# Four-layer cross-attention on eight cores: context and key weights ahead of the query in layer L0, another order of value splits, masks and x asked for by GpSimd

## The chip, the cores and the metric

One Trainium2 chip, one launch on its 8 cores. Each core computes one batch of eight; the cores exchange nothing. The metric is the device time of the slowest core in microseconds; the time of a kernel is the median of its runs.

## The reference

x is (8, 112, 512), the context (8, 375, 512), all float32. Four layers change x one after the other, each with cross-attention to the same context and a feed-forward part of 512 to 2048 to 512. The first, L0, is a perceiver layer: the keys and values come from context and x together, 375 + 112 rows.

```
h = concatenate([context, x])                 # 487 rows
q = x @ q_w + q_b                             # 16 heads of 32
k, v = h @ kv_w + kv_b
attn = softmax(where(mask, q . k / 32, -inf)) # the integer mask hides context rows; x is never hidden
y = attn @ v @ out_w + out_b + x
out = gelu(rmsnorm(y) * postnorm_w @ mlp_w1 + mlp_b1) @ mlp_w2 + mlp_b2 + x
```

L1 has two cross-attentions with 16 heads of 128 each and a learned bias row behind keys and values, L2 one attention with the boolean mask, and L3 is of L0's form.

## The kernel before, in words

**Units.** All weights are cut into units of 128 partitions x 2048 float32 (1 MiB, `WT` is 2048): ("q", g), ("k", g), ("v", g), ("o", g) for head group g (4 chunks of 128 columns), ("w1", m, u) and ("w2", m, u) for the feed-forward parts. L0 is group 0, L1 has groups 1 to 8, L2 is 9, L3 is 10. A ring of 12 slots in SBUF holds them (`place_units`); SP loads unit after unit in the order of `UNITS`, each in two halves with a semaphore each, and waits where a slot is still being read (lines 479 to 501).

**Exact products from two float32r halves.** Keys, values, out and fc2 multiply split operands: ScalarE copies a piece rounded to float32r (line 728, "hi"), VectorE subtracts that from the raw piece (line 869, "lo"), and TensorE adds three products hi hi, hi lo, lo hi (lines 540 to 542). The context is split the same way, with x transposed (`hT`, from `x_t`) behind it as columns 376 to 487. The query (line 587) and fc1 (line 669) multiply raw float32 weights: no split is needed, only the landing.

**One plan.** `make_plan` writes out by hand one list of items, and each of PE, ScalarE, VectorE and GpSimd walks it and does its own share of each item: ("split", unit, piece) is ScalarE's and VectorE's, ("keys", g, c) is 12 matmuls on TensorE and then the copies hi and lo of ScalarE and VectorE into `K`, ("values", g, t) is 12 matmuls for a tile of rows, ("scores", g, c, part) is six matmuls for two heads on TensorE (line 603) and on VectorE the mask added with the row's extreme (line 938), ("exps", ...) is ScalarE's (line 787), ("other queries", g) VectorE's split of query chunks 1 to 3 (line 923 and 869), ("norm", ...) VectorE's reciprocal and product (line 950), ("turn", ...) TensorE's transposes of the probabilities (line 615), ("resid", i) VectorE's sum of x and a bias row `brow` that GpSimd asked for (lines 518 and 522). An engine does its items strictly in the order of the plan, and waits on semaphores for what it needs; what stands later in the plan waits behind it. Scores of head pair n + 2 need the bank of pair n back; keys and values share two banks.

**The start.** SP asks for the query unit, the context in two halves, the key unit in two halves, then the integer mask (spread over 112 partitions), x, the boolean mask and two value bias rows (lines 494 to 498), then the units v, k of group 1, o, v of group 1 and so on. ScalarE asks for `x_t` and the vectors. TensorE warms up with 11 matmuls on the identity (`WARM`), does the query, keys (0,0) and (0,1), and then the attention of L0; `enter_wide(0, ...)` places the two splits of ("v", 0) behind the first and the second pair of exps. `wide_attention` goes on with turn(0,0,0). The item "masks" turns both masks into numbers to add and subtracts the value rows.

Of the kernel before, what the change touches and what calls it, by code (L numbers as in the profile page):

```python
# [21 lines left out]
I32 = mybir.dt.int32  # L22
U8 = mybir.dt.uint8
# [4 lines left out]
B, LQ, LC, D = 8, 112, 375, 512  # L28
P = 128
KC = D // P  # L30
# [4 lines left out]
WT = KC * GF  # L35
# [45 lines left out]
for _n, _k in VECTORS:  # L81
    COL[_n] = NV
    NV += _k


def make_plan():
# [13 lines left out]
    def put(*items):  # L100
        plan.extend(items)
# [4 lines left out]
    def split(unit, pieces=(0, 1)):  # L106
        put(*[("split", unit, i) for i in pieces])
# [79 lines left out]
    put(("warm", "start", 0), ("load", ("q", 0)))  # L187
# [3 lines left out]
    split(("k", 0))  # L191
    put(("prepare",), ("query", 0))
    put(("keys", 0, 0), ("masks",), ("keys", 0, 1))
    v_0, k_1, o_0, v_1 = both(("v", 0)), both(("k", 1)), both(("o", 0)), both(("v", 1))
    enter_wide(0, [v_0[0], ("keys", 0, 2)], [v_0[1]], [("values", 0, 0)], [("values", 0, 1), ("resid", 0)])
# [50 lines left out]
UNITS, SPLITS, LAST_READ = [], [], {}  # L246
for _item in PLAN:
    _u = _item[1] if _item[0] in ("split", "load") else unit_of(_item) if _item[0] in READS else None
    if _u is not None and _u not in UNITS:
        UNITS.append(_u)  # L250
    if _item[0] == "split" and _u not in SPLITS:
        SPLITS.append(_u)
    if _item[0] in READS:
        LAST_READ[_u] = _item
# [55 lines left out]
HOME, HIGH = place_units()  # L310
ARRIVAL, _count = {}, [0] * SLOTS
for _u in UNITS:
    _count[HOME[_u][0]] += 1
    ARRIVAL[_u] = _count[HOME[_u][0]]
# [22 lines left out]
WARM = {("start", 0): 11, ("norm", 7): 12, **{("norm", i): 4 for i in (0, 1, 2, 3, 4)}, **{("h", i): 3 for i in range(8)}}  # L337
# [16 lines left out]
def program(nc, ctx_d, xt_d, x_d, w_d, vec_d, rows_d, value_rows_d, mask_int_d, mask_bool_d, out_d):  # L354
    with ExitStack() as st:
# [3 lines left out]
        def sem(name):  # L359
            return st.enter_context(nc.semaphore(name))  # L360
# [40 lines left out]
        brow_in = [sem(f"bias_row_in{i}") for i in range(2)]  # L401
        vrow_in = [sem(f"value_bias_in{i}") for i in range(2)]
# [16 lines left out]
        def in_raw(unit, piece):  # L419

            return raw_in[HOME[unit][0]][piece], 16 * ARRIVAL[unit]
# [10 lines left out]
        def split_done(unit, piece=1):  # L432

            return w_split, 2 * SPLITS.index(unit) + piece + 1
# [43 lines left out]
        @block.sync  # L478
        def _(sp):
            for unit in UNITS:  # L480
                slot, old = HOME[unit]
                if old is not None:
                    sp.wait_ge(*slot_free(old))
                for piece, arrived in enumerate(raw_in[slot]):
                    if unit[0] == "ctx":
                        ks = slice(2 * piece, 2 * piece + 2)
                        rows = raw_of(unit)[:, 0:KC * LP].rearrange("p (k t) -> p k t", k=KC)
                        sp.dma_start(rows[:, ks, 0:LC], ctx_d[:, ks, :]).then_inc(arrived, 16)
                        continue
                    half = slice(piece * WT // 2, (piece + 1) * WT // 2)  # L490
                    sp.dma_start(raw_of(unit)[:, half], w_d[WEIGHTS.index(unit)][:, half]).then_inc(arrived, 16)
                if unit == ("k", 0):

                    sp.dma_start(mask_i[0:LQ, 0:LC].bitcast(I32), mask_int_d.broadcast_to([LQ, LC])).then_inc(mask_i_in, 16)
                    sp.dma_start(x[0:LQ, :], x_d).then_inc(x_in, 16)
                    sp.dma_start(prob[0:LQ, 7, :].bitcast(U8)[:, 0:LC], mask_bool_d.broadcast_to([LQ, LC])).then_inc(mask_b_in, 16)
                    sp.dma_start(value_rows[0:8, 0, :], value_rows_d[0]).then_inc(rows_in, 16)
                    sp.dma_start(value_rows[0:8, 1, :], value_rows_d[1]).then_inc(rows_in, 16)
# [6 lines left out]
        def _(pool):  # L505
# [6 lines left out]
                               pattern=[[-1, P]], channel_multiplier=1).then_inc(const, 1)  # L512
            for item in PLAN:
# [23 lines left out]
        def _(pe):  # L537
# [16 lines left out]
            def keys(item, g, c):  # L554
# [166 lines left out]
        def _(act):  # L721
# [144 lines left out]
        def _(dve):  # L866
# [13 lines left out]
            def prepare_masks(item):  # L880
# [3 lines left out]
                dve.tensor_scalar(mask_i[0:LQ, 0:LC], mask_i[0:LQ, 0:LC].bitcast(I32), 0.0, MASKED, ALU.is_equal, ALU.mult).then_inc(masks, 1)  # L884
                dve.wait_ge(mask_b_in, 16)
# [4 lines left out]
                dve.wait_ge(masks, 2)  # L890

            def split(item, unit, piece):
                n = 2 * SPLITS.index(unit) + piece + 1
                dve.wait_ge(w_hi, n)
                half = slice(piece * WT // 2, (piece + 1) * WT // 2)
# [134 lines left out]
            for item in PLAN:  # L1030
# [4 lines left out]
                elif item[0] == "masks":  # L1035
                    prepare_masks(item)
# [103 lines left out]
```

## Time and profile before

| | us |
|---|---|
| median of three runs (538.09 to 554.03) | 540.15 |
| the profiled execution | 539.09 |
| its span, slowest core (core 3) | 537.3 |
| TensorE busy in the span | 505.7 |
| VectorE, ScalarE busy | 309.8, 293.3 |
| weights asked for by SP | 152 DMAs of 512 KB |

The profile is of one execution. Its times count from the first instruction of a core; the last two microseconds or so between span and time lie around it. TensorE (PE, and its weight loads as PEld) is busy for 94% of the span, but that count follows a model of matmul ends. PEclk is the clock that TensorE was granted, as a share of 2.4 GHz: 0.50 is 1.2 GHz. A row of the timeline ends, in brackets, with the idle time before it and what ended it. ACT is ScalarE, DVE VectorE, POOL GpSimd.

### The profile page before, as it was taken

What the parts mean: (1) busy time and instruction counts of PE and PEld (TensorE: products, weight loads), DVE (VectorE), ACT (ScalarE), POOL (GpSimd) and SP (SyncE); (2) the same over time, 40 slices, a digit from 0 to 9 for tenths busy, and PEclk for the clock granted to TensorE, in tenths of its full rate; (3) what the DMA queues carried; (4) which work ended last, traced back from release to release, by engine and by line L of the source; (5) the groups of instructions that cost most, each with busy time, mean ns of one, the idle gap of its engine ahead of it and who ended that gap; (6) DMA issues with size and microseconds to landing.
All of it is one profiled execution on the core that took longest, in us unless ns stands there. A gap on an engine that the chain in (4) does not pass through costs nothing.

```text
span 537.3 us, 9073 instructions; the slowest of 8 cores (530.2 to 537.3 us)
## 1 busy us (share of the span) xinstructions
PE 505.7 (94%) x3358; PEld 434.3 (81%) x3358; DVE 309.8 (58%) x682; ACT 293.3 (55%) x638; POOL 14.5 (3%) x33
## 2 busy tenths in 40 slices
PE   6879999999989999999999999999998998899897
PEld 5647787988878999989989989888766797766795
DVE  1563862656465655765574656637568265378373
ACT  2344783646565565655465656646459365358471
POOL 0000000001000000010000000000000100000000
PEclk8877999999999999999999999999989999899999
DMA  8994407793060543554091726669970169701000
GB/s 195 291 286 165 157 7 277 228 318 146 16 222 0 158 157 117 197 184 150 0 271 44 229 85 181 212 195 263 356 232 9 34 211 300 275 29 51 2 1 18
DMA packets 24282, 84.21 MB, mean 157 GB/s; under 512 B 3088, under 2 KB 3968, under 8 KB 24240
## 3 DMA queue, kind: packets, MB, share of 16 engines
q1 hardware_dynamic: 22976, 81.17, 47.7%
q0 software_dynamic: 976, 2.08, 1.4%
q8 instruction: 29, 0.48, 0.4%
q10 hardware_dynamic: 288, 0.37, 0.2%
q14 instruction: 13, 0.11, 0.1%
HBM read 83.37 MB, written 0.23 MB: 156 GB/s over the span
## 4 chain that ended last, share of the span: by engine, by line
PE 68%; issue 16%; ACT 7%; DVE 6%; DMA 2%; SPq 0%; POOL 0%; POOLq 0%; DVEq 0%
PE bank L540 15%; PE bank L542 14%; PE bank L541 14%; PE bank L669 8%; PE bank L587 5%; PE bank L603 5%; PE bank L615 3%; PE bank L628 3%; DVE wsp L869 3%; DMA raw<-weights 2%; ACT wsp L728 2%; ACT prob L787 2%; PE bank L636 1%; ACT L724 1%; DVE K L870 0%
## 5 line engine op out<-in xcount | busy, mean ns | idle before, releaser
L869 DVE TENSOR_TENSOR wsp<-raw,wsp 128x1024 fp32r<-128x1024 f32 x98 | 117.8, 1224 | 45.4 <-ACT wsp L728 45.2
L728 ACT ACTIVATE wsp<-raw 128x1024 fp32r<-128x1024 f32 x98 | 100.8, 1057 | 16.0 <-PE bank L542 12.7
L540 PE MATMUL bank<-ctx,wsp 128*128 128x376 f32 (+1 forms) x176 | 65.5, 372 | 2.5 <-DVE wsp L869 2.5
L540 PE MATMUL bank<-wsp,ctx 128*128 128x512 f32 (+3 forms) x140 | 60.0, 428 | 4.1 <-DVE wsp L869 4.1
L541 PE MATMUL bank<-ctx,wsp 128*128 128x376 f32 (+1 forms) x176 | 61.6, 350 | 0.0
L542 PE MATMUL bank<-ctx,wsp 128*128 128x376 f32 (+1 forms) x176 | 61.1, 347 | 0.0
L669 PEld LDWEIGHTS bank<-hT,raw 128*128 128x128 f32 x512 | 58.8, 192 | 2.5 <-issue 1.6
L669 PE MATMUL bank<-hT,raw 128*128 128x112 f32 x512 | 59.1, 275 | 1.2 <-ACT hT L729 1.2
L542 PE MATMUL bank<-wsp,ctx 128*128 128x512 f32 (+3 forms) x140 | 57.4, 410 | 0.0
L541 PE MATMUL bank<-wsp,ctx 128*128 128x512 f32 (+3 forms) x140 | 57.3, 409 | 0.0
L728 ACT ACTIVATE V<-bank 128x512 f32<-128x512 f32 (+3 forms) x35 | 20.9, 598 | 65.8 <-PE bank L542 65.8
L603 PE MATMUL bank<-K,Q 32*112 32x488 f32 (+2 forms) x240 | 46.7, 381 | 4.0 <-issue 2.4
L587 PE MATMUL bank<-hT,raw 128*128 128x112 f32 x352 | 44.2, 286 | 3.6 <-DMA hT<-x_t 2.5
L587 PEld LDWEIGHTS bank<-hT,raw 128*128 128x128 f32 x352 | 42.9, 202 | 4.2 <-DMA hT<-x_t 2.7
L615 PE MATMUL bank<-ident,prob 112*128 112x112 f32 (+3 forms) x272 | 36.4, 263 | 3.8 <-DVE prob L950 2.8
L603 PEld LDWEIGHTS bank<-K,Q 32*112 32x112 f32 (+1 forms) x240 | 27.9, 174 | 14.2 <-issue 6.9
L540 PEld LDWEIGHTS bank<-ctx,wsp 128*128 128x128 f32 x176 | 33.9, 193 | 6.5 <-issue 5.3
L540 PEld LDWEIGHTS bank<-wsp,ctx 128*128 128x128 f32 (+3 forms) x140 | 27.2, 194 | 13.4 <-issue 4.1
L615 PEld LDWEIGHTS bank<-ident,prob 112*128 112x128 f32 (+3 forms) x272 | 29.5, 142 | 10.1 <-issue 5.4
L787 ACT ACTIVATE prob<-prob,low 112x488 f32<-112x488 f32 (+1 forms) x48 | 31.8, 670 | 8.4 <-DVE low L938 8.4
L870 DVE SCALAR_TENSOR_TENSOR K<-bank,vec,K 128x375 fp32r<-128x375 f32 (+2 forms) x44 | 27.5, 624 | 13.3 <-ACT K L729 13.3
L542 PEld LDWEIGHTS bank<-ctx,wsp 128*128 128x128 f32 x176 | 34.0, 193 | 1.3
(91 smaller groups left out, 759.5 us busy)
## 6 DMA issues: line engine op xcount, KB each, us to landing
raw<-weights SPq DMA_DIRECT2D x152, 512.0 KB, 6.7
brow<-bias_rows POOLq DMA_DIRECT2D x9, 224.0 KB, 6.8
raw<-ctx_t SPq DMA_DIRECT2D x2, 375.0 KB, 10.1
hT<-x_t ACTq DMA_DIRECT2D x1, 224.0 KB, 8.0
x<-x_rows SPq DMA_DIRECT2D x1, 224.0 KB, 14.3
out<-x SPq DMA_DIRECT2D x1, 224.0 KB, 2.4
mask_i<-mask_int SPq DMA_DIRECT2D x1, 164.1 KB, 14.3
vec<-vectors ACTq DMA_DIRECT2D x1, 138.0 KB, 9.2
```

Source lines behind the costliest of these rows:

```text
L540: pe.matmul(out, lhs(HI), rhs(HI), start=start, stop=False)
L541: pe.matmul(out, lhs(HI), rhs(LO), start=False, stop=False)
L542: return pe.matmul(out, lhs(LO), rhs(HI), start=False, stop=stop)
L587: last = pe.matmul(half_bank((T_B, Q_B), c), w[:, k, c * P:(c + 1) * P], hT[:, k, :], start=k == H_ORDER[0], stop=k == H_ORDER[-1])
L603: last = pe.matmul(S_B[S_USERS.index(user) % 2][0:LQ, 0:L.cols], Q[r, a, c * LQ:(c + 1) * LQ], K[r, slot, b, 0:L.cols], start=(a, b) == (H ...
L615: last = pe.transpose((T_B, Q_B)[n][0:m, t * LQ:(t + 1) * LQ], prob[0:LQ, score_row(g, SCORE[g, c] + j), t0:t0 + m], ident[0:LQ, 0:LQ])
L628: last = pe.matmul(PV_B[:, 0:LQ], V[0:m, g % 2, t, c * P:(c + 1) * P], PT[0:m, CHUNK[g, c] % 2, t * LQ:(t + 1) * LQ], start=t == 0, stop=t ...
L669: last = pe.matmul(b[:, c * LQ:(c + 1) * LQ], w[:, k, c * P:(c + 1) * P], hT[:, k, :], start=k == H_ORDER[0], stop=k == H_ORDER[-1])
L728: return act.activation(dst, src, ACT.Copy, scale=scale)
L787: act.activation(row, src, ACT.Exp, bias=low[0:LQ, n % 8:n % 8 + 1], scale=-1.0, accum_out=den[0:LQ, n % 8:n % 8 + 1]).then_inc(s_exp, 1)
L869: return dve.tensor_tensor(dst, src, hi.bitcast(F32), ALU.subtract)
L870: return dve.scalar_tensor_tensor(dst, src, bias, hi.bitcast(F32), ALU.add, ALU.subtract)
```

## The change

It alters the plan at the start and the loads of L0. The query unit is asked for behind the context and the key unit; the key unit comes in four quarters with a semaphore each, is split by quarters, and the keys' matmuls wait by quarter. The query item stands behind keys (0,0) and (0,1). The first split of v(0) stands ahead of the first exps, the second ahead of the second scores; the other query chunks ahead of the second exps; the item "masks" is cut in two, the integer mask ahead of keys (0,1), the rest behind norm (0,0,0). GpSimd asks for the integer mask right behind its constants, and, once the second context half has landed, for the boolean mask, the value rows and x, which SP no longer does. One more warm-up matmul.

```diff
+def pieces_of(unit):
+    return 4 if unit == ("k", 0) else 2
...
-    put(("warm", "start", 0), ("load", ("q", 0)))
+    put(("warm", "start", 0))
     split(("ctx", 0))
     put(("x_split", 0))
-    split(("k", 0))
-    put(("prepare",), ("query", 0))
-    put(("keys", 0, 0), ("masks",), ("keys", 0, 1))
+    split(("k", 0), range(pieces_of(("k", 0))))
+    put(("prepare",), ("load", ("q", 0)))
+    put(("keys", 0, 0), ("mask",), ("keys", 0, 1), ("query", 0))
     v_0, k_1, o_0, v_1 = both(("v", 0)), both(("k", 1)), both(("o", 0)), both(("v", 1))
-    enter_wide(0, [v_0[0], ("keys", 0, 2)], [v_0[1]], [("values", 0, 0)], [("values", 0, 1), ("resid", 0)])
+    put(*pair("scores", 0, 0), v_0[0], *pair("exps", 0, 0), ("keys", 0, 2), v_0[1])
+    put(*pair("scores", 0, 1), ("other queries", 0), *pair("exps", 0, 1), *pair("norm", 0, 0), ("other masks",), ("values", 0, 0))
+    put(*pair("scores", 0, 2), ("values", 0, 1), ("resid", 0))
...
-WARM = {("start", 0): 11, ("norm", 7): 12,
+WARM = {("start", 0): 12, ("norm", 7): 12,
...
         # SP
-                for piece, arrived in enumerate(raw_in[slot]):
+                for piece, arrived in enumerate(first_k_in if unit == ("k", 0) else raw_in[slot]):
...
-                    half = slice(piece * WT // 2, (piece + 1) * WT // 2)
+                    half = part_of(unit, piece)
                     sp.dma_start(raw_of(unit)[:, half], w_d[WEIGHTS.index(unit)][:, half]).then_inc(arrived, 16)
-                if unit == ("k", 0):
-                    sp.dma_start(mask_i ...), sp.dma_start(x ...), sp.dma_start(prob ...), sp.dma_start(value_rows ...) twice
...
         # GpSimd, behind the identity
+            pool.dma_start(mask_i[0:LQ, 0:LC].bitcast(I32), mask_int_d.broadcast_to([LQ, LC])).then_inc(mask_i_in, 16)
+            pool.wait_ge(*in_raw(("ctx", 0), 1))
+            pool.dma_start(prob[0:LQ, 7, :].bitcast(U8)[:, 0:LC], mask_bool_d.broadcast_to([LQ, LC])).then_inc(mask_b_in, 16)
+            pool.dma_start(value_rows[0:8, 0, :], value_rows_d[0]).then_inc(rows_in, 16)
+            pool.dma_start(value_rows[0:8, 1, :], value_rows_d[1]).then_inc(rows_in, 16)
+            pool.dma_start(x[0:LQ, :], x_d).then_inc(x_in, 16)
...
         # TensorE, keys
-                    pe.wait_ge(*split_done(("k", g), k // 2))
+                    pe.wait_ge(*split_done(("k", g), k * pieces_of(("k", g)) // KC))
...
         # ScalarE and VectorE, split
-                half = slice(piece * WT // 2, (piece + 1) * WT // 2)
+                half = part_of(unit, piece)
```

## Rows read from the trace of the kernel before

**Rows 1.** Cores: span and mean granted clock of three of the eight.
```profile
core 0: 535.1 us, clock 0.981
...
core 2: 530.9 us, clock 0.987
...
core 3: 537.3 us, clock 0.971
```

**Rows 2.** Line 615, 30 to 50 us, cores 0, 2, 3: duration ns min/median/max, first and last start.
```profile
L615 PE MATMUL bank<-ident,prob x8: 257/259/259, 45.7 to 46.4; 112*128 112x112 f32 x4, 112*120 112x112 f32 x2, 112*112 112x112 f32 x2
...
L615 PE MATMUL bank<-ident,prob x16: 258/259/261, 39.9 to 45.2; 112*128 112x112 f32 x8, 112*120 112x112 f32 x4, 112*112 112x112 f32 x4
...
L615 PE MATMUL bank<-ident,prob x8: 257/259/260, 46.2 to 46.9; 112*128 112x112 f32 x4, 112*120 112x112 f32 x2, 112*112 112x112 f32 x2
```

**Rows 3.** Timeline of core 3, the loads: start us, us, engine line op.
```profile
3.52 1.39 SPq L491 DMA_DIRECT2D raw<-weights  x2
...
10.25 6.03 PE L587 MATMUL bank<-hT,raw 128*128 128x112 f32 x30 [0.74 <-DMA raw<-weights]
...
16.32 1.06 ACT L728 ACTIVATE wsp<-raw 128x1024 fp32r<-128x1024 f32 x1 [2.29 <-DMA raw<-weights]
...
18.45 1.06 ACT L728 ACTIVATE wsp<-raw 128x1024 fp32r<-128x1024 f32 x1 [1.08 <-DMA raw<-weights]
...
19.54 1.22 DVE L869 TENSOR_TENSOR wsp<-raw,wsp 128x1024 fp32r<-128x1024 f32 x1 [0.91 <-ACT wsp L728]
```

**Rows 4.** Timeline of core 2, keys to values.
```profile
17.13 1.06 ACT L728 ACTIVATE wsp<-raw 128x1024 fp32r<-128x1024 f32 x1 [1.22 <-DMA raw<-weights]
...
23.69 0.91 PE L603 MATMUL bank<-K,Q 32*112 32x488 f32 x6
...
29.74 0.47 PE L540 MATMUL bank<-wsp,ctx 128*128 128x512 f32 x1 [1.44 <-DVE wsp L869]
...
34.58 0.50 PE L540 MATMUL bank<-wsp,ctx 128*128 128x512 f32 x1 [3.22 <-DVE wsp L869]
```

**Rows 5.** Timeline of core 3, TensorE: scores, a chunk of keys, a chunk of values.
```profile
25.83 0.92 PE L603 MATMUL bank<-K,Q 32*112 32x488 f32 x6
...
26.67 0.48 PE L540 MATMUL bank<-ctx,wsp 128*128 128x488 f32 x1
...
29.22 0.39 PE L542 MATMUL bank<-ctx,wsp 128*128 128x488 f32 x1
...
41.06 0.80 PE L540 MATMUL bank<-wsp,ctx 128*128 128x512 f32 x1
...
45.92 0.48 PE L542 MATMUL bank<-wsp,ctx 128*128 128x512 f32 x1
```

**Rows 6.** Window of core 1: each engine's busy us (count), then PEclk, DMA share, GB/s.
```profile
2.00:18.00 16.00, 12.45 (x58) 11.66 (x59) 3.77 (x6) 5.22 (x7) 0.00 (x0) 1.00 0.98 266
```

**Rows 7.** The page, part 5: the query's matmuls over the whole span.
```profile
L587 PE MATMUL bank<-hT,raw 128*128 128x112 f32 x352 | 44.2, 286 | 3.6 <-DMA hT<-x_t 2.5
```

**Rows 8.** Windows of core 3 (twice) and of core 2.
```profile
10.00:15.00 5.00, 4.75 (x22) 4.75 (x23) 2.35 (x3) 2.13 (x3) 0.00 (x0) 0.50 1.02 295
...
36.00:46.00 10.00, 9.28 (x24) 6.44 (x25) 5.61 (x18) 0.60 (x1) 0.00 (x0) 0.50 0.91 342
...
23.00:40.00 17.00, 12.34 (x59) 8.30 (x58) 11.83 (x31) 6.67 (x13) 0.00 (x0) 1.00 1.01 341
```

**Rows 9.** Core 3: an issue by GpSimd, and the landing of its two (tile brow).
```profile
20.36 0.69 POOL L518 DMA_DIRECT2D brow<-bias_rows  x1 [18.79 <-DMA x<-x_rows]
...
DMA to landing us min/median/max: 8.9/9.7/10.4
```

**Rows 10.** Timeline of core 3, VectorE: a score reduction, the split of a query chunk.
```profile
27.35 0.66 DVE L938 CUSTOM_DVE_ANT_0 prob<-bank,mask_i 112x488 f32<-112x488 f32 x1
...
36.58 0.21 DVE L923 CAST Q<-prob 128x112 fp32r<-128x112 f32 x1
...
36.83 0.27 DVE L869 TENSOR_TENSOR Q<-prob,Q 128x112 fp32r<-128x112 f32 x1
```

More of the change, by code:

```diff
@@ L244 @@
 READS = ("keys", "values", "query", "out", "fc1", "fc2")
-UNITS, SPLITS, LAST_READ = [], [], {}
+UNITS, SPLITS, SPLIT_AT, LAST_READ = [], [], {}, {}
 for _item in PLAN:
@@ L251 @@
     if _item[0] == "split" and _u not in SPLITS:
+        SPLIT_AT[_u] = sum(pieces_of(u) for u in SPLITS)
         SPLITS.append(_u)
@@ L312 @@
 for _u in UNITS:
-    _count[HOME[_u][0]] += 1
+    _count[HOME[_u][0]] += _u != ("k", 0)
     ARRIVAL[_u] = _count[HOME[_u][0]]
@@ L336 @@
         S_USERS.append(_item)
-WARM = {("start", 0): 11, ("norm", 7): 12, **{("norm", i): 4 for i in (0, 1, 2, 3, 4)}, **{("h", i): 3 for i in range(8)}}
+WARM = {("start", 0): 12, ("norm", 7): 12, **{("norm", i): 4 for i in (0, 1, 2, 3, 4)}, **{("h", i): 3 for i in range(8)}}
 T_USERS = [i for i in PLAN if i[0] in ("query", "turn")]
@@ L401, in program @@
         brow_in = [sem(f"bias_row_in{i}") for i in range(2)]
+        first_k_in = [sem(f"first_keys_in{i}") for i in range(4)]
         vrow_in = [sem(f"value_bias_in{i}") for i in range(2)]
@@ L419, in in_raw @@
         def in_raw(unit, piece):
+            if unit == ("k", 0):
+                return first_k_in[piece], 16
             return raw_in[HOME[unit][0]][piece], 16 * ARRIVAL[unit]
@@ L430, in slot_free, with split_done, part_of @@
             return read_done(LAST_READ[old]) if LAST_READ[old] else split_done(old)
-        def split_done(unit, piece=1):
-            return w_split, 2 * SPLITS.index(unit) + piece + 1
+        def split_done(unit, piece=None):
+            return w_split, SPLIT_AT[unit] + (pieces_of(unit) if piece is None else piece + 1)
+        def part_of(unit, piece):
+            width = WT // pieces_of(unit)
+            return slice(piece * width, (piece + 1) * width)
         def read_done(item):
@@ L489, in _ @@
                         continue
-                    half = slice(piece * WT // 2, (piece + 1) * WT // 2)
+                    half = part_of(unit, piece)
                     sp.dma_start(raw_of(unit)[:, half], w_d[WEIGHTS.index(unit)][:, half]).then_inc(arrived, 16)
-                if unit == ("k", 0):
[L494 to L498, printed above, removed]
             sp.wait_ge(added, len(ADDS))
@@ L878, in prepare, with prepare_mask @@
                 last.then_inc(prepared, 1)
-            def prepare_masks(item):
+            def prepare_mask(item):
                 dve.wait_ge(mask_clear, 4)
@@ L884, in prepare_masks, with prepare_other_masks @@
                 dve.tensor_scalar(mask_i[0:LQ, 0:LC], mask_i[0:LQ, 0:LC].bitcast(I32), 0.0, MASKED, ALU.is_equal, ALU.mult).then_inc(masks, 1)
+                dve.wait_ge(masks, 1)
+            def prepare_other_masks(item):
                 dve.wait_ge(mask_b_in, 16)
@@ L890, in prepare_masks @@
                 dve.wait_ge(masks, 2)
+                dve.wait_ge(prepared, 2)
             def split(item, unit, piece):
-                n = 2 * SPLITS.index(unit) + piece + 1
-                dve.wait_ge(w_hi, n)
-                half = slice(piece * WT // 2, (piece + 1) * WT // 2)
+                dve.wait_ge(w_hi, SPLIT_AT[unit] + piece + 1)
+                half = part_of(unit, piece)
                 if unit[0] == "ctx":
@@ L1034, in _ @@
                     prepare(item)
-                elif item[0] == "masks":
-                    prepare_masks(item)
+                elif item[0] == "mask":
+                    prepare_mask(item)
+                elif item[0] == "other masks":
+                    prepare_other_masks(item)
                 elif item[0] == "x_split":
```

## The prediction, made before the changed kernel was timed

> **What bounds the kernel now.** I read three views in this order: the cores, the time of one late landmark on several cores, and the timeline of the first 47 us. The program ends with its slowest core, and three of them end at 530.9, 535.1 and 537.3 us though they do the same work [rows 1]. The landmark is the first transpose of probabilities (the item turn(0,0,0)): it begins at 45.7 us on core 0, 39.9 on core 2, 46.2 on core 3 [rows 2]. Span less landmark is 489.4, 491.0 and 491.1 us. So what core 3 has over core 2 at the end (6.4 us) it had already at the landmark (6.3 us). From there the tail is about constant and TensorE has it; no later idle time absorbs an early gain. Whatever the change moves, it moves the landmark of the slowest core, and the time is landmark + 491.1 + 1.8 (the profiled execution took 539.09 us, its span 537.3).
>
> What fills the time up to the landmark on core 3 [rows 3]: the query's matmuls finish at 16.3 us in the shadow of loads; the two halves of the key weights land at 16.3 and 18.5; a half costs 1.06 us on ScalarE and 1.22 on VectorE before TensorE may use it, so keys can't start before 18.6. On core 2 the last half lands at 17.1, and scores start at 23.7 [rows 4]; on core 3 at 25.8 [rows 5]. After that there are two holes in TensorE: values(0,0) waits for the split of the first value half (1.4 us) and of the second (3.2 us on core 2) [rows 4], because ScalarE does the exps, and VectorE the score reductions, ahead of these splits. Behind such a hole the granted clock may fall.
>
> **Front: the loads.** The query weights (1.05 MB) leave the place ahead of context and keys. From 2 to 18 us the engines are full and core 1 moves 266 GB/s [rows 6], so the last piece of the key weights lands 1.05/266 = 3.9 us sooner if nothing takes the place. But the mask, x and value rows (0.17 + 0.23 + 0.04 + 0.03 = 0.47 MB), which stood behind the keys in SP's queue, are now asked for by GpSimd: the integer mask at once, the others when the context is in. No row shows two such queues next to the keys. Ends: they cost the keys nothing (0), or all their bytes go first, 0.47/266 = 1.8 us, and with the small pieces they could eat the whole gain (3.9). I take 1.8, since the keys still fly for several us after the context is in. Net -2.1 us: 15.0 on core 2, 16.3 on core 3. The page DMA: Bandwidth & Descriptors (Queues, rings and completion order) of the Trainium skill says that each DMA engine takes turns between the queue rows that have work; by that rule the transfers go beside the keys and the sum stays at 531.8, while strict order of asking would leave only the mask ahead, 0.6 us, and give 530.6.
>
> Quarters: after the last landing only half of 1.06 + 1.22 us remains, 1.25 with hand-overs, where 2.3 stood before, so 1.1 us less. Eight instructions instead of four add two fixed starts on each engine, in time in which both wait for data: nothing. SP loses five small issues: nothing, for it had asked for both key halves by 4.9 us [rows 3], long before they landed. One more warm-up matmul: nothing, TensorE is idle until the first key quarter.
>
> **Front: what is late next.** The query is no longer in the shadow. A chunk of keys is 12 matmuls, 2.7 us at 2.4 GHz (first to last 2.55 us) and some 5.2 at 1.2 GHz, going by the chunk of values at 41 to 46 us (4.86 first to last) [rows 5]. The query is 16 matmuls, which the profile has as 32 records: 44.2 us for eleven queries, 4.0 us each [rows 7]; at the low level 22 records took 4.75 us, so 6.9 for 32 [rows 8]. Its weights come 1.05 MB behind the keys, 3.9 us later at 20.2, and are wanted when keys(0,1) is done, about 21 to 22: just in time. From the last key landing to the first scores (call it S): 1.25 (split) + 1.0 (three matmuls, 0.7 to 1.3) + 3.5 for keys(0,1) (2.7 to 5.2, TensorE coming out of an idle stretch, where core 3 was granted 0.50 from 10 to 15 us [rows 8]) + 4.0 (query) = 9.75. Core 3: 16.3 + 9.75 = 26.1 (before 25.8); core 2: 24.8 (before 23.7). The first part of the change thus brings about nothing: the loads give 2.1, the quarters 1.1, and the query takes it back. If all goes well (no cost for the small transfers, all at 2.4 GHz) S is 14.5 + 1.25 + 0.7 + 2.7 + 4.0 = 23.2 on core 3; if TensorE stays low up to S, 16.3 + 1.25 + 1.3 + 5.2 + 6.9 = 31.0.
>
> The mask must be ready 1 us after S. It is asked for at 1.6 us; the two row transfers that GpSimd asks for in this trace land within 10.4 us [rows 9], so by 12: covered. x is asked for last, at about 14.5, lands by 25, and the bias row asked for behind it by 35.5; VectorE wants it at S + 13 = 39 (below: norm(0,0,0) done at S + 10.5, other masks 1.4, third scores 1.3). Covered with 3.6 us. If that cover goes, VectorE stands, with norm(0,0,1) queued behind (done at S + 14.7), for which TensorE waits at S + 17: landmark, then 0.8 of transposes, 0.9 of scores and 2.7 of values.
>
> **Behind S: the order.** Both value splits now stand ahead of the second scores. On core 2, at full clock throughout, S to landmark was 39.9 - 23.7 = 16.2 us [rows 2, 4]. Minus the two holes (4.65) leaves 11.6. New waits, worked out from S: score reductions to S + 2.2 (two of 0.66 [rows 10]), first value half split by S + 3.5, TensorE's keys(0,2) to S + 3.7, their two copies to S + 5.2, ScalarE's second value half to S + 5.5, VectorE's to S + 6.75. TensorE comes to that half at S + 5.95: waits 0.8. Then VectorE reduces the second scores to S + 8.0 and splits query chunk 1 (0.21 + 0.27 [rows 10]) to S + 8.5, TensorE stands ready at 8.15: waits 0.4. So 11.6 + 1.2 = 12.8 us. The exps come later, which hides nothing: norm(0,0,0) is done at S + 10.5, before its transpose. The other masks and the value rows (1.4 us of VectorE) stand behind that norm: covered until the second transpose at S + 17.
>
> Here is also the gain on the slow cores. Core 3 took 46.2 - 25.8 = 20.4 us, 4.2 more than core 2. Its clock stood at 0.50 from 36 to 46, behind its second hole, core 2's at 1.00 from 23 to 40 [rows 8]. With stalls of 0.8 and 0.4 instead of 1.4 and 3.2, I take it that the second low stretch does not come.
>
> **Sum.** Core 3: landmark 26.1 + 12.8 = 38.9, against 46.2, so 7.3 us less: span 530.0, time 531.8. Core 2: 37.6 (-2.3). By terms on core 3: S +0.3, holes and new waits -3.4, low clock -4.2. The median of the runs shown is 1.1 us above the profiled execution; I leave the forecast at 531.8 and let the range hold that.
>
> **Rivals.**
> A, the front pays too: S at 21.9 (17.13 - 3.9 + 1.25 + 0.7 + 2.7 + 4.0) as on core 2 for all cores, landmark 34.7, time 527.6. For it: core 1 was granted 1.00 from 2 to 18 us [rows 6]. Against: TensorE waits idle longer than before, and core 3 came out of its first waits at 0.50 [rows 8]. Chance 0.17.
> B, the clock stays low through keys and query: S = 31.0, landmark 43.8, time 536.7. For it: core 3's low stretch of 10 us; against it: work is unbroken from the first key quarter. 0.15.
> C, the keys land no sooner, as the small transfers eat the gap (the front then does not do what it says): S = 18.45 + 9.75 = 28.2, landmark 41.0, time 533.9. 0.05.
> D, the other side: the query on the path and a clock that does not come back until the landmark. S = 31.0, then the 11.6 us of work, at nearly half the speed, take some 20 and hide the new waits: landmark 51, time 543.9. It decides once the low clock outlasts S by 4.8 us (46.2 = 31.0 + 12.8 + half of 4.8). Against: between core 3's two low stretches its keys ran at full speed, 2.55 us a chunk [rows 5]. 0.04.
> E, VectorE's work holds up GpSimd's asking: if each of the four issues has to sit out two splits of 1.22 us, x and then the bias row land 9.8 us later, at 45; VectorE stands some 6 us, TensorE some 3.7: time 535.5. In the trace the issue at 20.36 beside a VectorE split took no longer than 0.69 us [rows 9]: 0.03. [...]
>
> **How the numbers follow.** Forecast 0.56, A 0.17, B 0.15, C 0.05, D 0.04, E 0.03. The forecast's own spread is 529.5 to 534.5. With A at the bottom and B at the top the range is 527 to 537.5; D and part of B's upper side stay out. Two per cent (about what a measurement of this kernel tells from no change) is 529.3 and 551.0 about the median. Faster by more: A and the forecast's lowest edge, 0.22. Slower by more: 0.02, D grown further. Within: 0.76.
>
> **What would show it.** Right: last key quarter split at 15 to 18 us, query matmuls behind keys(0,1), S at 24 to 26.5, waits of values(0,0) under 1 us, the landmark 12 to 13.5 us behind S on all cores, no clock of 0.50 behind S. Wrong: a landmark later than 42 on a core (then low clock or a late transfer), S below 23 (query or loads better than I think), or a tail much off 491 us.

## The result, and the profile after

The changed kernel takes 531.01 us (median of four runs, 530.26 to 531.6). Beside it the kernel before took 538.09 and 540.15. The ratio is 0.9859 (95% interval 0.9837 to 0.9880; the quotient of the plain means is 0.985), so it is 1.4% faster. In a later series it took 531.87 beside 538.05 for the kernel before: ratio 0.9883 (0.9859 to 0.9907). In some executions of the kernel before and of several variants a die runs at a lower clock far behind the code in question; times and ratios leave these out and where too few others were left no ratio is given, while the profiles of e3 and e7 are of such executions and are read up to the landmark alone.

The forecast was 531.8, range 527 to 537.5. The time came where it was put. What was misread is how small a difference can be measured: the interval is 0.2% wide on each side, and the 0.76 for "within 2%" stood for "no change that can be told".

The profiled execution took 531.6 us. Cores of after, as in [rows 1]: span and mean granted clock.

```profile
core 0: 527.1 us, clock 0.987
...
core 2: 527.4 us, clock 0.987
core 3: 529.6 us, clock 0.982
...
core 6: 527.9 us, clock 0.987
```

The landmark of [rows 2] is now line 629; the same view of cores 0, 2, 3 and 6, 25 to 50 us:

```profile
L629 PE MATMUL bank<-ident,prob x24: 258/259/315, 36.2 to 47.3; 112*128 112x112 f32 x12, 112*120 112x112 f32 x6, 112*112 112x112 f32 x6
...
L629 PE MATMUL bank<-ident,prob x24: 257/259/314, 38.1 to 49.3; 112*128 112x112 f32 x12, 112*120 112x112 f32 x6, 112*112 112x112 f32 x6
...
L629 PE MATMUL bank<-ident,prob x24: 257/259/316, 37.1 to 48.2; 112*128 112x112 f32 x12, 112*120 112x112 f32 x6, 112*112 112x112 f32 x6
...
L629 PE MATMUL bank<-ident,prob x24: 258/259/314, 38.5 to 49.7; 112*128 112x112 f32 x12, 112*120 112x112 f32 x6, 112*112 112x112 f32 x6
```

The landmark lies at 36.2 to 38.5 us on all eight cores, where it lay at 39.4 to 46.2. The spread between the cores (6.8 us) has shrunk to 2.3.

The timeline of core 3 after, against [rows 3 to 5]: first the loads and issues, then the query and what follows the first scores (S).

```profile
8.79 0.54 POOL L523 DMA_DIRECT2D prob<-mask_bool  x1 [6.29 <-DMA raw<-ctx_t]
...
9.37 0.94 DVE L883 TENSOR_TENSOR ctx<-raw,ctx 128x752 fp32r<-128x752 f32 x1 [2.00 <-ACT ctx L742]
9.83 0.50 POOL L525 DMA_DIRECT2D prob<-value_rows  x1
...
10.33 0.56 POOL L526 DMA_DIRECT2D x<-x_rows  x1
11.66 0.63 ACT L742 ACTIVATE wsp<-raw 128x512 fp32r<-128x512 f32 x1 [1.86 <-DMA raw<-weights]
...
12.82 2.03 ACT L742 ACTIVATE wsp<-raw 128x512 fp32r<-128x512 f32 x3 [0.53 <-DMA raw<-weights]
...
19.90 0.45 PE L601 MATMUL bank<-hT,raw 128*128 128x112 f32 x2
21.48 3.60 PE L601 MATMUL bank<-hT,raw 128*128 128x112 f32 x30 [1.14 <-DMA raw<-weights]
...
25.01 0.92 PE L617 MATMUL bank<-K,Q 32*112 32x488 f32 x6
...
29.39 1.05 ACT L742 ACTIVATE wsp<-raw 128x1024 fp32r<-128x1024 f32 x1
30.47 1.23 DVE L883 TENSOR_TENSOR wsp<-raw,wsp 128x1024 fp32r<-128x1024 f32 x1 [0.22 <-ACT wsp L742]
31.75 0.50 PE L554 MATMUL bank<-wsp,ctx 128*128 128x512 f32 x1 [0.53 <-DVE wsp L883]
33.03 0.28 DVE L883 TENSOR_TENSOR Q<-prob,Q 128x112 fp32r<-128x112 f32 x1
33.36 0.92 PE L617 MATMUL bank<-K,Q 32*112 32x488 f32 x6
37.10 0.93 PE L629 MATMUL bank<-ident,prob 112*128 112x112 f32 x8
```

The reader sees: the key quarters are split as they land, the last is done on ScalarE by 14.85 us (before, the last half began at 18.45); the query's matmuls stand alone on the path for 5.2 us with their wait; behind the first scores one wait of 0.53 us is left of 1.4 and 2.4 (3.2 on core 2). S comes 0.8 us sooner here, the landmark 9.1.

Windows of core 3 after, columns as in [rows 8]:

```profile
9.00:16.00 7.00, 2.84 (x7) 2.37 (x8) 4.61 (x11) 3.33 (x6) 1.89 (x4) 0.51 1.00 260
...
23.00:40.00 17.00, 16.47 (x92) 11.94 (x92) 12.85 (x35) 9.91 (x23) 0.00 (x0) 1.00 0.96 291
```

Ahead of the keys TensorE is still granted 0.51. Behind S it is at 1.00 throughout. Before, core 3 stood at the lower level up to 46 us, and not only from the 36 us at which the window of [rows 8] begins. The timeline of core 3 before shows where that started:

```profile
31.88 0.47 PE L540 MATMUL bank<-wsp,ctx 128*128 128x512 f32 x1 [1.42 <-DVE wsp L869]
...
32.42 0.60 PE L542 MATMUL bank<-wsp,ctx 128*128 128x512 f32 x1
...
36.72 0.79 PE L540 MATMUL bank<-wsp,ctx 128*128 128x512 f32 x1 [2.42 <-DVE wsp L869]
```

The matmuls are slow from 32.4 us on, behind the first wait of 1.42 us and ahead of the second. The prediction puts this stretch behind the second hole. On cores 4 and 6 too it begins within a microsecond or so of the first wait (1.44 and 1.42 us); on cores 0, 1, 5 and 7 it begins behind the second, of 3.2. Core 2 had waits of 1.44 and 3.22 and no such stretch. So seven of the eight cores had a low stretch behind S before (3.4 to 13.7 us long), and none has one now.

The sum on core 3: S -0.8, S to landmark 20.4 to 12.1, so -8.3, and the tail (from the landmark to the end of the span) 491.1 to 492.5, +1.4: together the 7.7 us of the span.

### The profile page after: what moved, and what is told of

The parts are those of the page before. It is cut to its first block, busy times and chain, and to the rows that moved or that the text cites. A ratio compares the mean times of both kernels' runs of the same rounds, so it can differ in the third digit from the quotient of the medians.

```text
span 529.6 us, 9084 instructions; the slowest of 8 cores (527.0 to 529.6 us)
## 1 busy us (share of the span) xinstructions
PE 499.7 (94%) x3360; PEld 429.5 (81%) x3360; DVE 310.3 (59%) x684; ACT 293.9 (56%) x640; POOL 17.2 (3%) x38
## 4 chain that ended last, share of the span: by engine, by line
PE 68%; issue 17%; ACT 6%; DVE 5%; DMA 3%; SPq 1%; POOL 0%; POOLq 0%
PE bank L554 14%; PE bank L556 13%; PE bank L555 13%; PE bank L683 8%; PE bank L601 6%; PE bank L617 5%; PE bank L629 3%; PE bank L642 3%; DMA raw<-weights 3%; DVE wsp L883 3%; ACT wsp L742 2%; ACT prob L801 1%; PE bank L650 1%; ACT L738 1%; SPq L506 1%
## 5 line engine op out<-in xcount | busy, mean ns | idle before, releaser
L883 DVE TENSOR_TENSOR wsp<-raw,wsp 128x1024 fp32r<-128x1024 f32 (+1 forms) x100 | 118.1, 1202 | 40.4 <-ACT wsp L742 40.2
L742 ACT ACTIVATE wsp<-raw 128x1024 fp32r<-128x1024 f32 (+1 forms) x100 | 101.2, 1040 | 15.2 <-PE bank L556 12.7
L683 PEld LDWEIGHTS bank<-hT,raw 128*128 128x128 f32 x512 | 58.8, 192 | 2.5 <-issue 1.6
L683 PE MATMUL bank<-hT,raw 128*128 128x112 f32 x512 | 59.1, 275 | 1.2 <-ACT hT L743 1.2
L554 PE MATMUL bank<-wsp,ctx 128*128 128x512 f32 (+3 forms) x140 | 58.5, 418 | 0.8 <-DVE wsp L883 0.8
L556 PE MATMUL bank<-wsp,ctx 128*128 128x512 f32 (+3 forms) x140 | 56.2, 401 | 0.0
L555 PE MATMUL bank<-wsp,ctx 128*128 128x512 f32 (+3 forms) x140 | 56.0, 400 | 0.0
L601 PE MATMUL bank<-hT,raw 128*128 128x112 f32 x352 | 41.4, 275 | 1.5 <-DMA raw<-weights 1.1
L554 PEld LDWEIGHTS bank<-ctx,wsp 128*128 128x128 f32 x176 | 33.7, 191 | 10.5 <-issue 9.3
L601 PEld LDWEIGHTS bank<-hT,raw 128*128 128x128 f32 x352 | 40.3, 192 | 2.1 <-DMA raw<-weights 1.3
L556 PEld LDWEIGHTS bank<-ctx,wsp 128*128 128x128 f32 x176 | 33.8, 192 | 1.2
L555 PEld LDWEIGHTS bank<-ctx,wsp 128*128 128x128 f32 x176 | 33.9, 193 | 0.9
## 6 DMA issues: line engine op xcount, KB each, us to landing
x<-x_rows POOLq DMA_DIRECT2D x1, 224.0 KB, 10.5
```

What stands on the lines that cost most here:

```text
L554: pe.matmul(out, lhs(HI), rhs(HI), start=start, stop=False)
L555: pe.matmul(out, lhs(HI), rhs(LO), start=False, stop=False)
L556: return pe.matmul(out, lhs(LO), rhs(HI), start=False, stop=stop)
L601: last = pe.matmul(half_bank((T_B, Q_B), c), w[:, k, c * P:(c + 1) * P], hT[:, k, :], start=k == H_ORDER[0], stop=k == H_ORDER[-1])
L683: last = pe.matmul(b[:, c * LQ:(c + 1) * LQ], w[:, k, c * P:(c + 1) * P], hT[:, k, :], start=k == H_ORDER[0], stop=k == H_ORDER[-1])
L742: return act.activation(dst, src, ACT.Copy, scale=scale)
```

## The experiments

The theory after the result: all of the gain lies behind S, part of it as the two holes, part as the low clock behind them; the front is a draw, because the query takes back what loads and quarters bring. The rivals: the front pays too; the holes are all and the clock is chance; the small transfers on GpSimd's queue hold back the keys. S is given as the mean of the eight cores (and their range): 24.3 (21.9 to 26.4) before; after 25.2 (24.1 to 26.4) in one profile, 24.6 (23.1 to 26.4) in another.

### The order alone, the front alone

Experiment e1_order_only is the kernel before with only the new order behind S; the front (query first, halves, SP's small transfers, "masks" in one) stays.

```diff
-    enter_wide(0, [v_0[0], ("keys", 0, 2)], [v_0[1]], [("values", 0, 0)], [("values", 0, 1), ("resid", 0)])
+    put(*pair("scores", 0, 0), v_0[0], *pair("exps", 0, 0), ("keys", 0, 2), v_0[1])
+    put(*pair("scores", 0, 1), ("other queries", 0), *pair("exps", 0, 1), *pair("norm", 0, 0), ("values", 0, 0))
+    put(*pair("scores", 0, 2), ("values", 0, 1), ("resid", 0))
```

> The kernel before with nothing but the new order behind the first scores (value splits ahead of the exps and of the second scores, other query chunks ahead of the second exps); loads, halves, SP's small transfers and the query's place are as before. Theory (the order makes the gain, the front is neutral): first scores at 22 to 26.5 us on the cores as before, the landmark 12.1 to 12.8 us behind them on every core, the slowest at about 38.9, ratio to the kernel before 0.985 to 0.988. Rival (the front makes the gain): the landmark stays at 43 us or later on some core, ratio 0.995 or above.

Experiment e2_front_only is the changed kernel with the old order behind S.

```diff
-    put(*pair("scores", 0, 0), v_0[0], *pair("exps", 0, 0), ("keys", 0, 2), v_0[1])
-    put(*pair("scores", 0, 1), ("other queries", 0), *pair("exps", 0, 1), *pair("norm", 0, 0), ("other masks",), ("values", 0, 0))
+    put(*pair("scores", 0, 0), *pair("exps", 0, 0), v_0[0], ("keys", 0, 2))
+    put(*pair("scores", 0, 1), *pair("exps", 0, 1), v_0[1])
+    put(("other queries", 0), *pair("norm", 0, 0), ("other masks",), ("values", 0, 0))
```

> The changed kernel with the old order behind the first scores (exps ahead of the value splits, other query chunks last). Theory: first scores at 24 to 26.5 us, holes of 1.4 and 2.4 to 3.2 us back, the landmark 16.2 us behind the scores where the clock stays at 1.00 and up to 20.5 where it falls, slowest 42 to 46, ratio 0.992 to 1.000. Rival (the front makes the gain): ratio 0.985 to 0.99.

Measured: the order alone gives 0.9841 (0.9799 to 0.9884), from two runs of 530.4 and 530.7 us; the front alone 1.0005 (0.9983 to 1.0028). With the order alone S is at 24.4 and the landmark at 35.6 to 38.0, 12.1 us behind S on all eight cores. Core 0 of it, 26 to 46 us, and the same window of core 6 with the front alone:

```profile
26.00:46.00 20.00, 19.47 (x102) 13.70 (x102) 13.84 (x36) 12.69 (x27) 0.00 (x0) 1.00 0.97 313
```

```profile
26.00:46.00 20.00, 15.90 (x58) 10.99 (x56) 11.30 (x30) 6.64 (x15) 0.00 (x0) 0.74 0.96 304
```

TensorE starts 102 matmuls in the one, 58 in the other. The timeline of core 6 with the front alone shows why:

```profile
25.30 0.91 PE L618 MATMUL bank<-K,Q 32*112 32x488 f32 x6
...
30.79 0.47 PE L555 MATMUL bank<-wsp,ctx 128*128 128x512 f32 x1 [0.87 <-DVE wsp L884]
...
35.63 0.80 PE L555 MATMUL bank<-wsp,ctx 128*128 128x512 f32 x1 [3.22 <-DVE wsp L884]
...
45.17 0.93 PE L630 MATMUL bank<-ident,prob 112*128 112x112 f32 x8
```

Behind the hole of 3.22 us the next matmul lasts 0.80 instead of 0.47: TensorE is at the lower level. All eight cores have this stretch here (landmark 16.9 to 20.0 us behind S), and on all of them it begins in or behind the second wait; none falls behind the first, which is 0.87 us here. So the order makes the whole gain, and the front nothing that can be measured (the interval leaves it 0.3% at most either way). The rival "the front pays too" falls. Which of the moves within the order counts most, the two value splits or the query chunks, no run separates.

### Holes or clock: dummies in the holes

Experiments e6_filled_holes and e11_filled_holes_again keep the order of before and put matmuls on the identity, whose result nobody reads, in the two holes. The items TensorE waits for come as late as before, but it works meanwhile.

```diff
                 for k in range(KC):
+                    if item == ("values", 0, 0) and k in (0, 2):
+                        warm_up(PV_B, (4, 9)[k // 2])
                     pe.wait_ge(*split_done(unit, k // 2))
```

> The kernel before; only TensorE gets 4 extra dummy matmuls ahead of values(0,0) and 9 in the middle of it, where it waits for the splits (holes of 1.4 and 2.4 to 3.2 us). The order and all waits stay. If the holes bring on the low clock, no core has a stretch at 1.2 GHz behind the first scores, the landmark lies 16.2 to 17 us behind them on all cores (up to 20.5 before), the slowest at 42.5 to 43, ratio 0.991 to 0.995: some 3.5 us of the 7.5 then belong to the clock and 4.1 to the holes themselves. Rival (the holes alone, or loads, make the slow cores slow): the landmark stays up to 20 us behind, ratio 1.000.

> The kernel before with its two holes filled by dummy matmuls, again, for an interval: the landmark 16.2 us behind the scores on all cores, ratio 0.990 to 0.994.

Measured: the first time 532.85 and 535.27 us, too few runs for a ratio; the second time 535.0 (534.4 to 536.5), ratio 0.9950 (0.9930 to 0.9969), just above the 0.990 to 0.994 expected. Timeline of core 3 of the second, and its window 26 to 46 us:

```profile
27.25 1.16 PE L547 MATMUL bank<-ident 128*128 128x128 f32 x8
28.67 0.51 PE L540 MATMUL bank<-wsp,ctx 128*128 128x512 f32 x1 [0.26 <-DVE wsp L871]
...
30.19 2.17 PE L547 MATMUL bank<-ident 128*128 128x128 f32 x18
...
33.61 0.50 PE L540 MATMUL bank<-wsp,ctx 128*128 128x512 f32 x1 [1.25 <-DVE wsp L871]
...
38.93 0.93 PE L617 MATMUL bank<-ident,prob 112*128 112x112 f32 x8
```

```profile
26.00:46.00 20.00, 18.49 (x108) 13.65 (x107) 11.16 (x29) 10.04 (x21) 0.00 (x0) 1.00 0.87 285
```

The same window of core 3 before:

```profile
26.00:46.00 20.00, 16.16 (x54) 10.79 (x53) 11.09 (x29) 6.60 (x13) 0.00 (x0) 0.66 0.93 303
```

In both profiles the landmark is 16.2 us behind S on every core, sixteen of sixteen: the value that core 2 alone had before. No low stretch begins behind S, though waits of 0.25 and 1.25 us remain. So the stretch comes of the holes; core 2 before shows that a hole does not bring it on every time. Its price is the 0.5% (2.7 us of 538, 1.7 to 3.8 by the interval) that the dummies gain; on the mean of the cores S to landmark falls from 18.6 to 16.2, 2.4 us. The holes themselves are the rest: 16.2 to 12.1 is 4.1 us, and from 535.0 to the 531.87 of the changed kernel beside it, it is 3.1. The last us between the two is in the tails of the slowest cores, 490.9 us with the dummies and 492.3 in the changed kernel's profile beside them.

### The front taken apart

Experiment e3_small_by_sp is the changed kernel with the small transfers back on SP, behind the key quarters and ahead of the query unit.

```diff
                     sp.dma_start(raw_of(unit)[:, half], w_d[WEIGHTS.index(unit)][:, half]).then_inc(arrived, 16)
+                if unit == ("k", 0):
+                    sp.dma_start(mask_i ...), sp.dma_start(x ...), sp.dma_start(prob ...), sp.dma_start(value_rows ...) twice
...
         # GpSimd
-            (its five dma_start and its wait for the context)
```

> The changed kernel, but SP asks for masks, x and value rows behind the four key quarters, as before, and GpSimd for none of them. Prediction's step (they cost the key weights 1.8 us when asked for by GpSimd): the last key quarter lands 1 to 1.8 us sooner than in the changed kernel, the query weights as much later, first scores at most 1 us sooner, time 0 to 1 us less. Rival, from the changed kernel's trace (its keys already land 4.2 us sooner on core 3, as if the small ones cost nothing): keys land within 0.5 us of the changed kernel, the query weights 1 to 2 us later, so the query waits for them: time 0 to 2 us more.

Measured: one run, 531.97 us, no ratio. S is at 24.4 (23.3 to 25.6) against 25.2 and 24.6, and keys start at 13.4 on the mean of the cores against 14.1 and 13.5. On core 3 the splits of the quarters start at 11.28, 12.13, 13.07 and 14.50, and S is reached here:

```profile
14.50 0.63 ACT L743 ACTIVATE wsp<-raw 128x512 fp32r<-128x512 f32 x1 [0.80 <-DMA raw<-weights]
...
23.86 0.93 PE L618 MATMUL bank<-K,Q 32*112 32x488 f32 x6
```

The last key quarter lands at 14.4 us on the mean, against 14.7 and 14.1 in the two profiles of the changed kernel: neither the 1 to 1.8 us sooner that was expected, nor does the query wait for its weights as the rival had it. So GpSimd's 0.47 MB cost the last key landing nothing that shows (0.3 us either way), and S 0.2 to 0.9. The two profiles of the changed kernel differ among themselves by 0.6, so no closer value is to be had from this.

Experiment e4_halves is the changed kernel with the key unit in two halves.

```diff
-    return 4 if unit == ("k", 0) else 2
+    return 2
...
-                for piece, arrived in enumerate(first_k_in if unit == ("k", 0) else raw_in[slot]):
+                for piece, arrived in enumerate(first_k_in[0:2] if unit == ("k", 0) else raw_in[slot]):
```

> The changed kernel with the first key unit in two pieces instead of four (landing, split and waits by halves). Prediction's step (quarters give 1.1 us): keys start 1.5 to 2 us later and end 1.1 later, first scores 1.1 us later on all cores, time 1.1 more than the changed kernel. Rival: TensorE at the low clock, or the landing of the query weights, sets the first scores and not the split, so nothing changes within 0.5 us.

Measured: one run, 533.08 us, no ratio. S is at 26.3 (25.3 to 27.1), 1.05 us later than in the first profile of the changed kernel and 1.7 later than in the second; keys start at 15.0 against 14.1 and 13.5, and the landmark is 12.1 behind S. The last key half lands at 13.7, sooner than the last quarter (14.7 and 14.1), so this difference is not that of the splits alone. Core 3:

```profile
14.24 1.06 ACT L742 ACTIVATE wsp<-raw 128x1024 fp32r<-128x1024 f32 x1 [0.19 <-DMA raw<-weights]
...
26.64 0.92 PE L617 MATMUL bank<-K,Q 32*112 32x488 f32 x6
```

Experiment e5_long_warm keeps TensorE busy longer at the start, with 30 warm-up matmuls instead of 12.

```diff
-WARM = {("start", 0): 12,
+WARM = {("start", 0): 30,
```

> The changed kernel with 30 warm-up matmuls at the start instead of 12, so that TensorE has work until about 13 us, where its first key quarter is ready. If the low clock of the first key matmuls (1.2 GHz for up to 6 us in the changed kernel) costs what its half speed says, keys and query run at 2.4 GHz, first scores come 1 to 2.5 us sooner on the cores, at 22.5 to 24.5 us (not sooner, for the query waits for its weights at 20 to 21.5), the time is 1 to 2 us less than the changed kernel's 531, ratio 0.982 to 0.984. Rival: the landing of the query weights sets the scores and not the clock; nothing changes within 0.5 us.

Measured: 530.56 us (530.12 to 532.67), ratio 0.9872 (0.9823 to 0.9921). The expected 0.982 to 0.984 was missed. S is at 24.3: cores 1 and 3 stand at 1.00 from 9 to 24 us and reach S at 22.8 and 22.2, but on the other six a low stretch comes later, between 13.8 and 19.1 us, and they reach S at 24.1 to 25.7. The program ends with the slowest core, so this gives nothing that can be measured. The dummies did not last up to the keys as was expected: they ended at 10.4 to 11.9 us, 1.9 to 4.3 us ahead of them. The length of that wait does not tell which core is spared: cores 1 and 3 waited 3.0 and 2.7 us, cores 5 and 7, which fell, 1.9.

### The query back in the shadow

If the query is what takes the front's gain back, then query first, with quarters and with the new order, must beat the changed kernel. Experiment e10_query_first is e3_small_by_sp with the query unit loaded first and its matmuls ahead of the keys.

```diff
-    put(("warm", "start", 0))
+    put(("warm", "start", 0), ("load", ("q", 0)))
...
-    put(("prepare",), ("load", ("q", 0)))
-    put(("keys", 0, 0), ("mask",), ("keys", 0, 1), ("query", 0))
+    put(("prepare",), ("query", 0))
+    put(("keys", 0, 0), ("mask",), ("keys", 0, 1))
```

> The changed kernel with the query put back: its weights ahead of context and keys, the item ahead of keys(0,0), masks and x by SP behind the keys; quarters and the new order stay. It differs from the run with the combined edits only by leaving out their two moves behind the scores. Theory (the query's new place costs more than the sooner keys bring, once the keys come in quarters): first scores mean 22.2 us against 25.2 in the changed kernel, the landmark 12.1 behind them, ratio 0.981 to 0.984, that is 1 to 2.5 us less than the changed kernel. Rival (the combined run owed it to its other edits): first scores mean 24 or more, ratio 0.986.

Measured: 527.60 us (527.12 to 532.35), ratio 0.9824 (0.9790 to 0.9859). S is at 21.6 (20.8 to 22.2), the landmark 12.1 behind it on all cores. Core 1:

```profile
10.19 5.23 PE L602 MATMUL bank<-hT,raw 128*128 128x112 f32 x30 [0.97 <-DMA raw<-weights]
...
17.28 0.63 ACT L743 ACTIVATE wsp<-raw 128x512 fp32r<-128x512 f32 x1 [0.58 <-DMA raw<-weights]
...
22.22 0.92 PE L618 MATMUL bank<-K,Q 32*112 32x488 f32 x6
34.34 0.93 PE L630 MATMUL bank<-ident,prob 112*128 112x112 f32 x8
```

The query runs for 5.23 us, and costs nothing, as it ends at 15.4, before the last key quarter is even there. Means of the eight cores tell what the query's place is worth. The last key quarter lands at 16.5, 2.1 us later than in e3_small_by_sp. The keys start at 15.3 (14.1 and 13.5 in the two profiles of the changed kernel), so 1.2 to 1.8 later. From their start to S it is 6.3 us instead of 11.1: 3.7 of that is the query itself, the rest, by these profiles, mostly clock, since TensorE, at work while it would wait, is granted 0.77 to 0.90 over 9 to 24 us instead of 0.66 to 0.77. Net, S comes 2.8 to 3.6 us sooner (21.6 against 24.4 in e3_small_by_sp, and 25.2 and 24.6).

Experiment e7_combined is e10's front with, beside it, all query chunks split right behind the query and the second value half split ahead of keys (0,2); e8_combined_warm and e12_combined_again are e7 with 20 warm-up matmuls, and 5 dummies behind the query.

```diff
-    put(("prepare",), ("load", ("q", 0)))
-    put(("keys", 0, 0), ("mask",), ("keys", 0, 1), ("query", 0))
+    put(("prepare",), ("query", 0), ("other queries", 0))
+    put(("keys", 0, 0), ("mask",), ("keys", 0, 1))
...
-    put(*pair("scores", 0, 0), v_0[0], *pair("exps", 0, 0), ("keys", 0, 2), v_0[1])
-    put(*pair("scores", 0, 1), ("other queries", 0), *pair("exps", 0, 1), ...
+    put(*pair("scores", 0, 0), v_0[0], *pair("exps", 0, 0), v_0[1], ("keys", 0, 2))
+    put(*pair("scores", 0, 1), *pair("exps", 0, 1), ...
...
+    # e8, e12: WARM start 20, ("warm", "middle", 0) behind the query: 5 on PV_B
```

> The new order with the old place of the query: query weights first, query ahead of the keys, masks and x by SP; key unit in quarters; besides, all query chunks are split ahead of the keys and the second value split stands ahead of keys(0,2). Theory: the query is back in the shadow of the loads (3.7 us) but the keys land 1.05 MB later, which is the same again; the quarters give 1.1: first scores at 21 to 25.5 us, mean 23.4; without the last hole (0.53) the landmark is 11.6 behind them; the slowest at 37, ratio 0.980 to 0.983. Rival (the query's new place does gain something of its own): ratio 0.986 or above.

> e7 with 20 warm-up matmuls at the start instead of 12, and 5 between query and keys, to keep the clock at 2.4 GHz up to the scores. If the clock ahead of the scores matters: first scores mean 22.4 us, cores within 2.5 us of each other, ratio 0.978 to 0.981. Rival: keys wait for their landing anyway, 0 against e7, or the dummies are in the way, +0.5.

> The combined kernel with dummies at the start and behind the query, again, for an interval: first scores mean 21.8 us, the landmark 11.5 behind them, ratio 0.978 to 0.982.

> The changed kernel itself once more, for a closer interval beside the next three on one chip: 0.984 to 0.988.

Measured: e7 529.81 and 527.99 us, ratio 0.9833 (0.9743 to 0.9923), S at 22.2 (expected 23.4), landmark 11.5 behind S on seven cores and 12.3 on core 3, which still waits 0.52 us for a value split; e8 526.92 and 528.5, ratio 0.9811 (0.9729 to 0.9893), S at 21.8; e12 528.65 (526.58 to 530.06), ratio 0.9828 (0.9805 to 0.9851), just above the 0.978 to 0.982 expected, S at 21.8, landmark 11.5 behind S. The changed kernel beside it (e9_after_again): 531.87 (530.47 to 532.8), ratio 0.9883 (0.9859 to 0.9907).

Both kernels with the query first are thus faster than the changed one: e12's interval lies wholly below its, e10's touches it at 0.9859. With the extra dummies one core of eight has a low stretch ahead of S, in e8 and in e12, where e7 has seven; S gains 0.4 us by it. Between e10 and e12 there is no difference that can be told; e7's extras save 0.6 us behind S by the profile, which the time doesn't show. e10 is the simplest of them and the version to keep.

## Why the prediction was right, and where it was not

**The time and the landmark.** Right in kind: the landmark of [rows 2] with a tail that is nearly constant. On core 3 the landmark was forecast at 38.9 and came at 37.1, on core 2 at 37.6 and came at 38.1.

**The tail of 491.1: mis-sized on the core that ends last.** It is 492.5 on core 3 now and 489.3 to 491.1 on the others. So the program ends with core 3, though core 6 has the last landmark (38.5). What makes the difference lies at the end; cores 3 and 6 after:

```profile
454.00:476.00 22.00, 20.85 (x87) 14.27 (x88) 12.12 (x38) 9.41 (x23) 0.00 (x0) 0.77 0.38 109
```

```profile
454.00:476.00 22.00, 19.62 (x96) 13.76 (x94) 13.10 (x40) 11.09 (x25) 0.00 (x0) 0.92 0.42 147
```

A clock of 0.77 instead of 0.92 over 22 us is 3.3 us of work at full speed; the tails differ by 3.1. This error of +1.4 and that of the landmark (-1.8) cancelled: it is luck that the forecast is closer to the result than its terms are.

**Key landing, -2.1 net: near the mean, but by two errors that cancelled.** The last quarter lands at 14.7 and 14.1 us on the mean of the cores in the two profiles, where the last half landed at 17.0: -2.3 and -2.9; on core 3 it is -4.2 (14.2 against 18.4). The net was put together from -3.9 for the query weights and +1.8 for the small transfers. e3, with neither ahead of the keys, lands at 14.4: the query weights are worth 2.6 and not 3.9, and the small transfers 0.3 either way, not 1.8. Why 1.05 MB less ahead gives only 2.6 us is open; the quarters may have a part in it, as the halves of e4 land at 13.7, 3.3 sooner than before. By the rule of turn-taking in the Trainium skill (DMA: Bandwidth & Descriptors, Queues, rings and completion order) the transfers go beside the keys, and the trace agrees so far: they cost less than their bytes would if all went first.

**Quarters, 1.1 us: right in size as far as it can be read.** e4 shows 1.05 of S against one profile and 1.7 against the other, with a landing that differs too.

**The query on the path, 4.0 us, "just in time": right to 0.3 us.** It takes 3.72 us in one piece on seven cores, and 0.45 and 3.60 on core 3, the only one that waits for the weights (1.14 us).

**From the last key landing to S, 9.75: mis-sized by 0.8.** It is 10.5 on the mean (14.7 to 25.2). The forecast took the keys mostly at full clock; on several cores they run in part at the lower level (core 6 was granted 0.74 from 16 to 24 us). On core 3 it is 10.8, of which 1.14 is the wait for the query weights.

**S, and "the front brings about nothing": right.** S was forecast at 26.1 on core 3, 1.1 too late (landing 2.1 too late, the way from there 1.0 too short); the mean over the cores is 1.0 later than before in one profile, 0.3 in the other. e2's ratio of 1.0005 is the direct answer. The prediction saw that the query takes the gain back, and did not go on to ask for quarters with the query left in the shadow (e10).

**S to landmark, 12.8: mis-sized by 0.7.** The wait for the second value half is 0.53, not 0.8: VectorE has it done 6.7 us behind S, as worked out, but TensorE comes to it at 6.2, not 5.95. The 0.4 for query chunk 1 is nothing: the chunk is ready at 33.31 and the scores start at 33.36, since TensorE itself comes to them so late.

**No second low stretch: right**, and the cause that was taken, the holes, is now shown (e11). The prediction took it for a consequence of the second hole; on three cores the first, of 1.4 us, was enough. A stall of 0.8 us was therefore less safe a guess than it seemed. The stall measured is 0.53, and behind the 0.87 of e2 no core fell.

**The covers.** x, bias row and other masks came in time: x landed at 20.8 us on core 3 (forecast 25), and VectorE adds x and the bias row at 37.3 without waiting for a transfer.

**The rivals.** A (S at 21.9 on all cores) falls: 24.1 to 26.4. B (low clock through keys and query) is there in a small part, the 0.8 us above, but S stays under 26.5 and far from its 31.0; D (low up to the landmark) falls on all cores. C falls, keys land sooner. E, the held-up issues, falls: GpSimd's issues beside the context splits of VectorE (9.37 to 10.85 us on core 3) took 0.50 to 0.56 us, as against 0.69 before [rows 9]. The Trainium skill (SBUF — State Buffer, SBUF: two separate sides) tells of a lock: while VectorE runs an operation in a 2-port perf mode, GpSimd cannot write descriptors. Beside the subtractions here no such thing shows.

**The step that failed.** "Two per cent (about what a measurement of this kernel tells from no change)", and with it the 0.76 for "within". No row of the prediction gives these two per cent; the one spread on view was that of the three times, 538.09 to 554.03. The runs showed a tenth of it: four runs of the changed kernel lie within 1.3 us in one series and 2.3 in the other, those of the kernel before within 1.3 to 3, and the interval about the ratio 0.9859 is 0.2% to each side. (The widest variant, e10, spans 5.2 us, and its interval is 0.35%.) The mechanism and the time of 531.8 called for a faster kernel: by the prediction's own cases (the forecast, A, B, C and E all end below 540.15) that had 0.96, and a gain of 1.5% should have been called one that will be seen.

**Open.** e10's S lies 2.7 us ahead of that of before, though its last key piece lands only 0.5 sooner (16.5 against 17.0). Its keys start 2.2 us sooner (15.3 against 17.5), on the first quarter and ahead of the last landing, which halves don't allow where pieces land far apart. e1_order_only is the nearest run with the query first, halves and the new order (it has besides one warm-up matmul less and "masks" in one item): its S is 24.4, 2.8 later than e10's. That would make quarters worth more there than the 1.05 of e4. It is read from the profiles alone; the two ran on different chips, and their ratios, 0.9841 (0.9799 to 0.9884) and 0.9824 (0.9790 to 0.9859), cannot be told apart.

## What to carry to other kernels

A wait of TensorE can cost twice, once as the wait (4.1 us here) and once as the low clock behind it (2.7), so look at the granted clock right behind each hole; dummies in the hole tell the two prices apart with one edit. Work whose operands are there early belongs in the shadow of the loads, even if that makes the next load later: here the query's matmuls put 3.7 us on the path for keys that start 1.2 to 1.8 us sooner. Judge what can be measured by how close the lowest runs lie to each other, not by the spread of all.

## What the runs showed that was not expected

Once the clock is full behind S, the stretch to the landmark is nearly the same on all cores, though S itself scatters by 2.3 us and more: 12.1 with the new order and 16.2 with dummies in the old, to 0.1 us on every core, and 11.5 with e7's order, but for core 3 of e7 (12.3) and core 0 of e8 (11.9), which waited for a value split. One core's timeline is nearly enough to read it.

The last stretch has a scatter of its own. The time from landmark to end comes in steps near 487.9, 489.4, 490.9 and 492.4 us. They follow how long TensorE stands at the lower level in low stretches at 451 to 476 us, as in the two windows above, and on some cores at 381 to 397. In the changed kernel's profile this decides which core is last: core 3, with the longest tail, and not core 6, with the latest landmark.
